# A metaformer block on one core: one-pass transpositions, new orders of the parts, and constant products in TensorE's gaps

**Profile.** The page is one execution under the profiler, slowest core; times in us unless marked ns, Lnnn a source line. Parts: engine busy times, 40 slices in busy tenths (PEclk is TensorE's granted clock), DMA queues, the critical chain, the costliest instruction groups (busy, mean ns, idle before and its releaser), DMA issues.

```text
span 410.7 us, 5254 instructions
## 1 busy us (share of the span) xinstructions
PE 344.7 (84%) x1751; PEld 188.1 (46%) x1751; DVE 278.7 (68%) x587; ACT 230.0 (56%) x392; POOL 92.8 (23%) x77
## 2 busy tenths in 40 slices
PE   4879899998927146689999999999999999888975
PEld 4357687876922032333443443443443444344222
DVE  3486995959441524727977968868959959966662
ACT  2445466464525314555756857857857856736631
POOL 5226271643410111211112112103103103102000
PEclk9699999999975758579999999999999999999988
DMA  6941000000000000028039048057066065073092
GB/s 153 178 119 31 1 2 2 0 2 1 2 1 0 0 2 1 0 74 339 1 103 336 0 128 311 0 155 285 0 207 233 0 229 211 3 292 144 26 344 95
DMA packets 25835, 41.17 MB, mean 100 GB/s; under 512 B 15376, under 2 KB 16144, under 8 KB 25808
## 3 DMA queue, kind: packets, MB, share of 16 engines
q1 hardware_dynamic: 25808, 40.83, 30.9%
HBM read 38.47 MB, written 2.36 MB: 99 GB/s over the span
## 4 chain that ended last, share of the span: by engine, by line
PE 41%; DVE 25%; issue 13%; ACT 10%; POOL 5%; DMA 3%; POOLq 1%; ACTq 0%; SPq 0%; DVEq 0%
PE ps L696 9%; PE ps L742 6%; PE ps L801 5%; POOL rstdA L457 4%; PE ps L605 3%; PE ps L712 3%; DVE HB L1186 3%; PE ps L618 2%; PE ps L530 2%; PE ps L513 2%; PE ps L727 2%; DVE qsum L964 2%; ACT XC L1336 2%; ACT HB L1388 2%; DVE ssA L1092 2%
## 5 line engine op out<-in xcount | busy, mean ns | idle before, releaser
L696 PE MATMUL ps<-ET,W1B 64*128 64x512 f32 x256 | 70.4, 655 | 6.9 <-ACT HB L1388 5.3
L1186 DVE TENSOR_TENSOR HB<-HB,GB 128x1024 f32<-128x1024 f32 x44 | 53.1, 1220 | 23.9 <-DMA GB<-spread 23.8
L1388 ACT ACTIVATE HB<-ps,B1B 128x1024 f32<-128x1024 f32 x44 | 47.8, 1111 | 9.4 <-PE ps L696 5.3
L457 POOL TENSOR_TENSOR rstdA<-varA,pow_half 128x8 f32<-128x8 f32 x16 | 28.8, 1801 | 90.8 <-DVE varA L886 90.8
L801 PE MATMUL ps<-HB,W2B 128*64 128x512 f32 x176 | 45.2, 617 | 3.7 <-DVE HB L1186 3.7
L457 POOL TENSOR_TENSOR rstdB<-varB,pow_half 128x8 f32<-128x8 f32 x8 | 14.0, 1750 | 124.7 <-DVE varB L886 124.7
L696 PEld LDWEIGHTS ps<-ET,W1B 64*128 64x128 f32 x256 | 21.9, 194 | 35.8 <-issue 12.0
L457 POOL TENSOR_TENSOR rstd<-var,pow_half 128x4 f32<-128x4 f32 (+1 forms) x24 | 29.0, 1217 | 21.1 <-DVE var L886 20.8
L742 PE MATMUL ps<-VP,WC 128*128 128x512 f32 x96 | 28.4, 450 | 1.4 <-ACT VP L1356 1.4
L1186 DVE TENSOR_TENSOR XC<-XC,GB 128x1024 f32<-128x1024 f32 x20 | 24.2, 1219 | 5.9 <-DMA GB<-spread 5.9
L472 POOL TENSOR_TENSOR QS<-QS,rqsum 128x512 f32<-128x512 f32 x16 | 16.9, 1057 | 44.1 <-DVE rqsum L967 44.1
(11 more groups left out here) (214 smaller groups left out, 666.7 us busy)
## 6 DMA issues: line engine op xcount, KB each, us to landing
GB<-spread SPq DMA_DIRECT2D x64, 512.0 KB, 7.9
out<-W1stage SPq DMA_DIRECT2D x8, 256.0 KB, 3.4
XC<-in_x SPq DMA_DIRECT2D x6, 256.0 KB, 5.7
T<-in_x SPq DMA_DIRECT2D x1, 512.0 KB, 3.7
W1A<-in_w1a SPq DMA_DIRECT2D x1, 512.0 KB
W1B<-in_w1b SPq DMA_DIRECT2D x1, 512.0 KB
W1stage<-in_wconv SPq DMA_DIRECT2D x1, 288.0 KB, 2.8
W1stage<-in_wcs SPq DMA_DIRECT2D x1, 288.0 KB, 3.0
```

The lines of the kernel that those rows point to most:

```text
L457: pool.tensor_tensor(out_, var, pow_half[:, 0:n], ALU.pow).then_inc(s[rstd_sem], 1)
L696: mm(ps[:, H_BANKS[n % 2][c], :], weights[half(c), :], tokens(half(c)), start=True, stop=True).then_inc(s["h"], 1)
L1186: tt(HG[b][e], HG[b][e], GB[:, e, :], ALU.mult).then_inc(s["f_hg"], 1)
L1388: av(HG[b][e], HID[n % 2], ACT.Gelu, bias=B1B[:, e:e + 1]).then_inc(s["gelu"], 1)
```

**Starting point.**

| | us |
|---|---|
| median of 3 runs | 410.23 |
| lowest, highest | 408.69, 413.77 |
| the profiled execution | 412.51 |
| its span | 410.7 |
| mean granted clock of TensorE over the span | 0.927 of 2.4 GHz |

**Computes.**

```
x = x + attention(ln_channels(x))         # linear attention, 8 heads of 16, softmax over tokens
t = tokens(x)
t = t + moe1(ln_tokens(t))                # router on the mean over tokens: 2 of 8 experts per image,
                                          # 64 -> 128 -> 64, gelu, then a layer norm
x = channels(t)
x = x + conv3x3(ln_channels(x))           # weights +1/-1, one scale per channel
t = tokens(x)
t = t + moe2(ln_tokens(t))                # gates per token, top 2 of 8; all 8 experts are computed
x = channels(t)                           # and weighted by the gates
```

**Change tried.** In words, by part:

- residual opens the bank with two instructions per chunk instead of one: a transposition of the input (is_transpose, written to every other block of 64 columns) and a product with the centring matrix alone (128 columns).
- u_to_channels is two transpositions; IDS, its column of ones, its memset and its copy are gone. The sums over tokens now come from ACT: u_channels is two ACTIVATEs of 128 columns with an accumulator output USUM, and u8 is reduced from that.
- f_start holds the four transpositions of TF alone; it opens the bank, waits for TF and for the bank of two images before, and runs earlier. The bias products are a part of their own, f_bias, with its own semaphore, on which the copy of the next gates waits.
- In the router, eight products of constants into a free bank stand between the second product and that with D2.
- Parts keep_warm0 to keep_warm11 each make two products of constants into a free bank, for image 0 alone (for the others they are empty).
- All lists of both plans are in a new order.

The core of the diff (the lists show two lines of each plan; the counts of preparation steps fall by one, as IDS is gone):

```diff
     vec=(
-        "b_probs b_first a_ss1+1 b_second b_weights a_normalise+1 f_gated5-1 f_gated6-1 f_gated7-1 f_gated0 "
...
+        "a_normalise+1 f_gated5-1 f_gated6-1 f_gated7-1 f_gated0 f_gated1 b_residual+1 b_centre+1 f_gated2 b_ss+1 "
...
     vec=(
-        "query_sum2-2 query_max3-2 sum_squares1_1-1 normalise1_0-1 sum_squares2_0-2 query_sum3-2 normalise1_1-1 "
...
+        "query_max0-1 sum_squares2_1-2 query_max1-1 normalise2_1-2 key_norm-1 query_sum0-1 sum_squares2_2-2 "
...
-        UT = sb("UT", [P, B, 4, P + 1])
+        UT = sb("UT", [P, B, 4, P])
+        USUM = sb("USUM", [P, B, 4])
...
-        IDS = sb("IDS", [P, P + 1])
...
                     for j in range(UT_):
                         t = g + 4 * j
-                        ins = mm(a[:, j * 256:(j + 1) * 256], XC[:, p, t * P:(t + 1) * P], ic, start=(j == 0), stop=False,
+                        both = a[:, j * 256:(j + 1) * 256].rearrange("p (i x c) -> p i x c", i=2, x=2)
+                        mm(both[:, :, 0, :], XC[:, p, t * P:(t + 1) * P], ident, start=(j == 0), stop=False,
+                           is_transpose=True, skip_group_check=True)
+                        ins = mm(both[:, :, 1, :], XC[:, p, t * P:(t + 1) * P], cen, start=False, stop=False,
                                  skip_group_check=True)
...
                     for i in range(2):
-                        ins = mm(ps[:, UT_BANK, i * (P + 1):(i + 1) * (P + 1)],
-                                 U[:, 2 * p + i, UT_ * g:UT_ * g + UT_, :].rearrange("p h c -> p (h c)"), IDS[:, :],
-                                 start=True, stop=True)
+                        ins = pe.transpose(ps[:, UT_BANK, i * P:(i + 1) * P],
+                                           U[:, 2 * p + i, UT_ * g:UT_ * g + UT_, :].rearrange("p h c -> p (h c)"), ident)
...
             rp.done(mm(r_ps[0:E, 0:E], ones[:, 0:E], R[:, 1, :], start=True, stop=True))
+            for _ in range(8):
+                mm(ps[:, AT_BANK[1], 0:256], ident, K[:, 0:256], start=True, stop=True)
             pe.wait_ge(s["router_dve"], RD_D2)
...
+            def constant_products(bank, count):
+
+                for _ in range(count):
+                    mm(ps[:, bank, 0:256], ident, K[:, 0:256], start=True, stop=True)
+
+            def keep_warm(k):
+                def part(b, par):
+
+                    if b == 0:
+                        constant_products(ACC_BANK[1], 2)
+                return part
...
             def f_start(b, par):
 
+                pe.wait_ge(s["b_t"], b + 1)
+                ge(pe, s["f_out"], b - 1)
                 for j in range(4):
-                    mm(acc(b)[:, j * P:(j + 1) * P], B2X[:, j, :], GT[:, par, :], start=False, stop=False,
-                       skip_group_check=True)
                     ins = mm(acc(b)[:, j * P:(j + 1) * P], TF[:, par, j].rearrange("p h c -> p (h c)"), ident,
-                             start=False, stop=False, skip_group_check=True)
+                             start=(j == 0), stop=False, is_transpose=True, skip_group_check=True)
                 ins.then_inc(s["f_start"], 1)
+
+            def f_bias(b, par):
+
+                pe.wait_ge(s["b_cwt"], b + 1)
+                for j in range(4):
+                    ins = mm(acc(b)[:, j * P:(j + 1) * P], B2X[:, j, :], GT[:, par, :], start=False, stop=False,
+                             skip_group_check=True)
+                ins.then_inc(s["f_bias"], 1)
...
-            rd.done(vr(u8[:, :], UT[:, :, :, P], X, ALU.add))
+            rd.done(vr(u8[:, :], USUM[:, :, :], X, ALU.add))
...
-                    src = ps[:, UT_BANK, 0:2 * (P + 1)].rearrange("p (b n) -> p b n", b=2)
-                    av(UT[:, 2 * p:2 * p + 2, g, :], src, ACT.Copy).then_inc(s["uT"], 1)
+                    for i in range(2):
+                        ins = av(UT[:, 2 * p + i, g, :], ps[:, UT_BANK, i * P:(i + 1) * P], ACT.Identity,
+                                 accum_out=USUM[:, 2 * p + i, g:g + 1])
+                    ins.then_inc(s["uT"], 1)
...
-                ge(act, s["f_start"], b - 1)
+                ge(act, s["f_bias"], b - 1)
```

More of the change, by code:

```diff
@@ L124 @@
[L124 to L125 removed]
+        "context_turned+1 q_to_channels0+1 u_to_channels1 context_out+1 centre0+2 set_outputs+2 centre1+2 "
+        "set_fold+2 queries3+1 q_to_channels1+1 residual0+1 u_to_channels2 residual1+1 attend0+1 xn_to_channels0+2 "
+        "u_to_channels3 attend1+1 xn_to_channels1+2 keys_values0+2 keys_values1+2 q_to_channels2+1 queries0+2 "
+        "set_second-2 residual2+1 queries1+2 q_to_channels3+1 attend2+1 queries2+2 kv_to_tokens+2 residual3+1 "
@@ L126 @@
+        "context+2 u_to_channels0+1 attend3+1"
     ).split(),
     vec=(
-        "query_sum2-2 query_max3-2 sum_squares1_1-1 normalise1_0-1 sum_squares2_0-2 query_sum3-2 normalise1_1-1 "
-        "sum_squares2_1-2 set_bo-1 normalise2_0-2 set_conv-2 normalise2_1-2 key_max-1 query_max0-1 set_layer1-2 "
-        "query_max1-1 query_sum0-1 key_norm-1 query_sum1-1 pick_context-1 sum_squares2_2-2 set_fold+1 "
-        "order_rows0+2 block_diagonal-1 sum_squares2_3-2 query_max2-1 sum_squares1_0 normalise2_2-2 order_rows1+2 "
@@ L132 @@
-        "normalise2_3-2"
+        "query_max0-1 sum_squares2_1-2 query_max1-1 normalise2_1-2 key_norm-1 query_sum0-1 sum_squares2_2-2 "
+        "pick_context-1 query_sum1-1 block_diagonal-1 sum_squares2_3-2 normalise2_2-2 query_max2-1 order_rows0+1 "
+        "set_fold+2 normalise2_3-2 set_conv-1 sum_squares1_0 set_bo sum_squares1_1 query_sum2-1 normalise1_0 "
+        "normalise1_1 query_max3-1 sum_squares2_0-1 query_sum3-1 normalise2_0-1 order_rows1+1 set_layer1-2 key_max"
     ).split(),
     act=(
-        "query_exp1+1 tokens_kv+1 query_channels0+1 square1_0+2 query_exp2+1 outputs+1 query_channels1+1 "
@@ L373, in build @@
             "b_eT", "b_et", "b_gate", "b_lg", "b_exp", "b_top", "b_cwT", "b_cwt", "b_out",
-            "h", "gelu", "f_hg", "f_start", "f_w2", "f_out", "f_stored",
+            "h", "gelu", "f_hg", "f_start", "f_bias", "f_w2", "f_out", "f_stored",
         ) + tuple(f"spread{e}" for e in range(E))}
@@ L701, in part @@
                     pe.wait_ge(s["a_sel"], 4 * b + 2 * k + 1)
-                    first_layer("a", k, b, W1S[:, k, :], lambda rows: UT[rows, b, :, 0:P])
+                    first_layer("a", k, b, W1S[:, k, :], lambda rows: UT[rows, b, :, :])
                 return part
@@ L801, in part @@
                         ins = mm(acc(b)[c * C:(c + 1) * C, :], W2B[:, e, :], HG[b][e][:, c * HALF:(c + 1) * HALF],
-                                 start=(e == 0), stop=(e == E - 1), skip_group_check=True)
+                                 start=False, stop=(e == E - 1), skip_group_check=True)
                     ins.then_inc(s["f_w2"], 1)
@@ L812, in _ @@
                        ("b_gates", b_gates), ("b_gates_turned", b_gates_turned)]
-                    + [("f_start", f_start)]
+                    + [("f_start", f_start), ("f_bias", f_bias)]
+                    + [(f"keep_warm{k}", keep_warm(k)) for k in range(12)]
                     + [(f"f_output{e}", f_output(e)) for e in range(E)]))
@@ L832, in set_fold @@
                 st.done(vec.tensor_copy(ident_r[:, :], ident))
-                st.done(vec.tensor_copy(IDS[:, 0:P], ident))
                 st.done(tt(row0[:, :], ident[:, 0:1], ident[:, C:C + 1], ALU.add))
```

36 lines of the change are left out of this document (15 added, 21 removed), and 9 rows, old and new, of the table pe.

**After the run.** Faster: a run takes 3.9% less time than it did.

The changed kernel takes 395.4 us (median of 4, 393.54 to 396.25) against 411.08 for the kernel before in the same runs: a ratio of 0.961 (95% interval 0.954 to 0.968). The profiled execution took 393.54, of which 391.8 are the span; against the 410.7 of the span before that is -18.9.

A forecast was written before the change was run, and what follows sets the result against it. PE's work was taken to bound attention and nearly fill the steady loop, but not the router. Attention -5.0, router -0.6, image 0 -0.9, loop -3.6 and tail -1.0 sum to -11.1: 399.1 us on the median, range 392 to 408.

The forecast's parts named there:

- A pair of 21.7: Attention, full pairs: each takes 21.7 us instead of 24.2, a gain of 2.5.
- the terms of 0.20 and 0.23 per unit: Attention, PE work: transpositions save 0.20 us per residual unit and 0.23 per u_to_channels unit, 1.7 per pair.
- the 0.8 of idle time left: Attention, full pair: of PE's 1.64 us idle time 0.8 stays, as DVE's wait for the keys does not vanish.
- The +2: First attention pair: set_conv's 3.01 us wait on DVE for a second load costs 2 us (-1 to +4.7).
- Rival B: Attention gives half its gain back: set_conv costs +4.7, accumulator reads on ACT hold full pairs to 1.35; 404.1 us, chance 0.14.
- I take as 0 (+1 ...): Start of the kernel: no change, or +1 us if set_outputs, ahead of the second centring, holds PE up for its loads.
- the -0.6 and -0.9: Constant products: router gains 0.6 us (-1.5 to +1.6), image 0 gains 0.9 (-3 to +2).
- the logits still wait for b_gates until 289.7; so of the 1.22 about 0.7 is gained: Steady loop: with f_gated4 moved, about 0.7 of ACT's 1.22 us wait for XNT goes; -0.6 taken per period.
- Rival A: Steady loop keeps its period, set by ACT's queue or DVE's work; 402.7 us, chance 0.18.
- that f_gated plus its own four records: Tail: one of two possible ends, last f_gated plus 0.9 us of records, at 404.8; tail term -1.0 (0 to -1.35).
- C: Transpositions in residual and f_start run as two records like a product, so full pairs gain nothing; 407.1 us, chance 0.06.
- D: Attention: more transpositions make the clock fall to 1.2 GHz, a pair's PE work becomes 35.5 us; 427 total, chance 0.09.

The follow-up runs named there:

- The table of four: First pair's length in four kernels: changed kernel 23.68 us, with set_conv's scale one pair later 24.06, with constant products in the first pair 26.09, with both 22.24.
- first experiment: The changed kernel without any constant product, in the router or for image 0; ratio to the kernel before 0.958 (0.948 to 0.968).

**Why the prediction was right, and where its steps were off.**

The stages by their marks in the two profiles (us):

| stage | forecast | measured |
|---|---|---|
| start, to the first BD | 0 | +1.4 (+0.5 to +1.4 with the scatter) |
| first pair | +2 | 0.0 |
| two full pairs | -2.5, -2.5 | -2.7, -3.8 |
| last pair, to u8 | -2 | -1.7 |
| u8 to image 0's convolution | -0.6 (router) | 0.0 |
| from there to f_hidden2 | -0.9 (image 0) | -2.8 |
| loop, per period | -0.6 | -1.2 (six periods: -7.4) |
| from the last gates to the end | -1.0 | -1.8 |

The forecast of faster held, and so did the price of a transposition and PE as what is short in a pair. The size was 11.1 where medians show 15.7 and the two profiles 18.9. Nearly half of the 7.8 that the profiles are apart from it is the loop, whose mechanism was read wrongly; the rest are sizes, and some errors cancel.

*Attention.* "A pair of 21.7" was right as a mean (21.52 and 20.39), and the terms of 0.20 and 0.23 per unit are in the chain. Too careful was the 0.8 of idle time left "because DVE's wait for the keys does not vanish": it did vanish with the new order (the old lists with the new transpositions keep 2.87 of it and stay at 22.95), and the third pair has 0.19 left. It is even shorter than the 20.9 to which the sum brought PE's own work; PE's busy time fell by 2.1 to 2.4 where the terms had 1.7, and what made the difference was not looked for. ACT's price was too high: a unit took 0.62 where 0.8 was forecast (+0.24 instead of +0.4), ACT's busy time in a pair rose by 0.8 to 1.0 instead of 1.6, and it was hidden as said.

*set_conv.* The +2 was the right mechanism, a wait of 2.90, but in this kernel it is covered by something that the forecast did not have: PE idles around the context, its clock falls to 0.50 from about 28.5 to 35, and the work stretches over the wait. The table of four shows both. (Before, set_conv stood behind the next pair's two normalisations and that of one unit, not of two.) Rival B did not come about: in the changed kernel the first pair pays nothing and the full pairs gain more than forecast; with the clock held, the wait did cost 2.4.

*Start.* "I take as 0 (+1 ...)" was mis-sized: the new places of set_outputs, set_bo and the input's rows together cost 1.3 to 2.2 at the first BD (the kernel with the old start). Which of them does it was not tried. The clock isn't it: the profile before has a stretch at the low clock here as well as in the router and image 0 (0.50 from 14 to 18 us, where the changed kernel has 1.00), and its start is the shorter one all the same.

*Router and image 0.* Of the -0.6 and -0.9, the products earn nothing in the end (first experiment). D2's product went 0.6 behind its data (0.75 to 1.55 forecast), and the first layer took 1.99 for 3.79. That slow products would push the convolution was right: two pairs of them take 2.04 and 2.02 ahead of it, and from the first transposition to the convolution are 4.32 us, 2.97 without any; this eats what the first layer had gained. Of the -2.8 behind it, 2.1 go with the products (22.90 without them), chiefly the convolution's 3.58 for 5.44, and are lost again by image 2's convolution; 0.7 come from the rest of the change. "The first products of the hidden layer at a better clock" did not come about: its first eight records take 3.79 in both kernels.

*The loop.* The step that failed is "the logits still wait for b_gates until 289.7; so of the 1.22 about 0.7 is gained". The logits began at 289.72 because DVE was at f_gated4 until then, not because b_gates ended then; it had ended at 289.28 in the kernel before:

```profile
288.21 1.07 PE L766 MATMUL ps<-GW,ET 128*128 128x16 f32 x8
```

After the change they begin as b_gates ends (303.35 + 1.02, and 304.41), and XNT comes 1.4 earlier behind the period's convolution (17.2 for 18.6). With DVE's old list the period is 0.86 longer, and PE's shorter work and the other lists make the rest of 1.2. Rival A, that the loop keeps its period, fell.

*The end.* PE still works back to back behind the last f_gated, 2.7 us instead of 2.25; "that f_gated plus its own four records" did not come about. The gain came from earlier gates, and the loads' scatter there is as large as the term.

*Rivals C and D.* C falls by the 0.11 of L606 in the chain. D falls: both full pairs have the clock at 1.00 with 40 transpositions of 128x128 each (and 8 small ones, L537, which the prediction's 24 leave out as well), and the transpositions alone raised it from 0.50 to 1.00 in the router. What the Trainium skill says of this ("TensorE: Matmul & The Clock Gate", "Part 4: PE-mode transpose") is not what these runs show.

**What to carry to other kernels.**

Before giving a wait the blame for an operation's start, look at what its engine did until then: an in-order engine that was busy to the last moment hides the earlier moment at which its data was there. Where two delays lie over each other, taking one away may gain nothing or make things worse; test both, and their pair. Work that is only there to hold the clock can pay where the engine has nothing else to do (the first pair, once the load's wait was gone); ahead of real work it runs slowly itself and can eat what it gains, as ahead of image 0's convolution.

**What was not expected of the hardware.**

A stretch of one-pass transpositions raised the granted clock from 0.50 to 1.00 (112.4 to 118.0 in the router). The clock's fall in the router is not the same in all kernels that have the same instructions there: with the router's eight products the first layer took 1.99 in nine profiles, the changed kernel's among them, and 3.68 in two (the old attention lists, and the products of image 0 moved), although D2's product stood at 118.43 in the changed kernel and at 118.78 in the latter. So the 1.99 of the changed kernel's profile is in part luck. Two accumulating ACTIVATEs of 128 columns, with their two reads of the accumulator, take 0.62 us in all where one copy of 258 columns took 0.38; the records' own lengths (277 and 206 ns) add up to more, as they overlap.
